# Query and key weights and constants loaded from ScalarE's queue, two context projections in front of the first transposition

## The chip, the cores and the metric

One Trainium2 chip, 8 cores. Each core runs the same program on its own sequence of a batch of eight; nothing is exchanged. The metric is the device time of the slowest core in microseconds.

## The reference

Per sequence: 256 rows, 128 features, in float32.

```python
x = x + xattn(layernorm(x), ctx, ctx, mask, ...)     # 16 heads of 8 features, scores / sqrt(8), softmax over 256 keys
x = x + ffn(layernorm(x), ...)

# ffn: 4 experts, 2730 hidden features, top 2 of 4 by the router
logits = x @ router_w
weights = softmax over the two largest logits, 0 for the other two experts
hidden = silu(x @ gate_w[e] + gate_b[e]) * (x @ up_w[e] + up_b[e])
out = sum over e of weights[:, e] * (hidden @ down_w[e] + down_b[e])
```

The inputs are x (8, 256, 128), the context (8, 256, 128), an integer mask over keys, the attention weights and the expert weights.

## The kernel before, in words

Each core loads its x, its context (already transposed by the host, features on partitions), the four attention matrices side by side in one array, and an array of constants: the identity for transpositions, selectors for head rows, and the biases of query and key.

The front goes like this. VectorE and GpSimd normalise x in two halves of 128 rows (L439 to L451, L246). TensorE transposes each half against the identity (L719), VectorE copies it from its bank to `xnT` (L474). ScalarE spreads the query and key weights to groups of heads (`wqk`, L310), keys first. TensorE then projects query and key for four groups of four heads (L714); the order of the eight projections is written out in `PROJ`, pairs of (0 for query or 1 for key, group). The first two are key projections: they need the context and the key weights, and neither x nor the constants. The first query projection covers only the first 128 rows; its other half follows later (L748). ScalarE (L319) and VectorE (L461) bring each result to the form in which the scores take it; GpSimd or VectorE separate the heads (L193).

Eight units of attention follow (two halves of rows times four groups): scores on TensorE (L764), mask and maximum on VectorE (L516), exponentials on ScalarE (L339), transposition (L776) and weighing of values (L792) on TensorE. Output projection, residual and the second normalisation close the attention. The feed-forward part runs 44 steps, each a pair of chunks of 128 hidden features of one expert. Every product there is made of three, from high and low parts (L895, L896, L898 for gate and up, L915, L916, L922 for down); the high parts of the weights are made on ScalarE (L416), the low ones on GpSimd (L281).

All loads are issued by SP, one after the other, in the order written down: x, query and key weights, context, constants, first mask half, value weights, second mask half, biases, then the expert weights into a ring of six buffers. All engines work through their instructions in the order written; they meet at semaphores. `s_wqkv`, `s_ctx` and `s_cst` count the landings of the weights, the context and the constants.

TensorE begins with a row of products on a constant tile, `keep_warm` (L724), whose results nobody reads; their number is `FRONT_WARM`. Then it waits for the spread key weights and the context, projects, waits for the constants, and transposes (L727 to L737).

Of the kernel before, what the change touches and what calls it, by code (L numbers as in the profile page):

```python
# [37 lines left out]

PROJ = [(1, 0), (1, 1), (0, 0), (0, 1), (1, 2), (0, 2), (1, 3), (0, 3)]
DIRECT = 2  # L40
FRONT_WARM, EARLY_WARM, TAIL_WARM = 14, 2, 8


C_ID, C_LO, C_HEAD, C_GE, C_GT, C_N = 0, P, P + 2, P + 6, P + 22, P + 38
# [3 lines left out]
def need(engine, sem, value):  # L48

    if value > 0:  # L50
        engine.wait_ge(sem, value)


def program(nc, x, ctxT, mask, wts, wo_heads, bv, bo, consts, wpair, wlast, biases, dbT, router, shares, out):
    ctx = ExitStack()
    with ctx:
        def sb(name, shape, dt=F32):
            return ctx.enter_context(nc.sbuf_tensor(name, shape, dt))

        def sem(name):  # L60
            return ctx.enter_context(nc.semaphore(name))


        cst = sb("cst", [P, C_ALL])
        ident = cst[:, C_ID:C_ID + P]
        w4 = sb("w4", [P, 4, P])
# [71 lines left out]
        s_x, s_cst, s_wqkv, s_wv, s_ctx = (sem("x_loaded"), sem("cst_loaded"), sem("wq_wk_loaded"),  # L138
                                            sem("wv_loaded"), sem("ctx_loaded"))
# [35 lines left out]
        def expert_of(m):  # L175
            return divmod(m, PAIRS)

        def blocks(m):

            return (3 * P, 5 * P) if expert_of(m)[1] == PAIRS - 1 else (4 * P, 6 * P)  # L180
# [5 lines left out]
        def width(n, g):  # L186

            return P if (n, g) == (0, 0) else S
# [9 lines left out]
        @block.sync  # L198
        def _(sp):
            sp.dma_start(x0[:, :, :], x.rearrange("(t p) c -> p t c", p=P)).then_inc(s_x, 16)  # L200
            sp.dma_start(w4[:, 0:2, :], wts[:, 0:2, :]).then_inc(s_wqkv, 16)
            sp.dma_start(ctx_sb[:, :], ctxT).then_inc(s_ctx, 16)
            sp.dma_start(cst[:, :], consts).then_inc(s_cst, 16)
            by_tile = mask.rearrange("(t p) k -> p t k", p=P)
            sp.dma_start(mask_sb[:, 0, :], by_tile[:, 0, :]).then_inc(s_mask, 16)
            sp.dma_start(w4[:, 2:3, :], wts[:, 2:3, :]).then_inc(s_wv, 16)
            sp.dma_start(mask_sb[:, 1, :], by_tile[:, 1, :]).then_inc(s_mask1, 16)
            sp.dma_start(bv_sb[:, :], bv.partition_broadcast(P)).then_inc(s_bv, 16)
            sp.dma_start(bo_sb[:, :], bo.partition_broadcast(P)).then_inc(s_bo, 16)
            for m in range(STEPS):  # L210
                if m == 2:
                    sp.dma_start(w4[:, 3:4, :], wts[:, 3:4, :]).then_inc(s_wo_in, 16)
                    sp.dma_start(wo_sb[:, :, :], wo_heads).then_inc(s_wo_in, 16)
                    sp.dma_start(wbias[:, :, :, :], biases).then_inc(s_ffnc, 16)
                    sp.dma_start(db_sb[:, :], dbT).then_inc(s_ffnc, 16)
                    sp.dma_start(rw[:, :], router).then_inc(s_ffnc, 16)
                if m == SHARES_AT:

                    sp.wait_ge(s_mixT, 1)
                    sp.dma_start(shares, mixT[:, :]).then_inc(s_shares, 16)  # L220
                    sp.wait_ge(s_shares, 16)
                    sp.dma_start(mixb[:, :, :, :].rearrange("p t e n -> p (t e n)"),
                                 shares.rearrange("r n -> (r n)").partition_broadcast(P)).then_inc(s_mixb, 16)
                e, pair = expert_of(m)

                need(sp, s_w, m - RAW_RING + 1)
                source = wlast[e] if pair == PAIRS - 1 else wpair[e, pair]
                sp.dma_start(wraw[m % RAW_RING][:, 0:blocks(m)[1]], source).then_inc(s_raw[m % RAW_RING], 16)
            sp.wait_ge(s_add, E)
            sp.dma_start(out, acc[:, :]).then_inc(s_out, 16)  # L230
            sp.wait_ge(s_out, 16)
# [70 lines left out]

        @block.scalar
        def _(act):
            act.wait_ge(s_pset, 2)
            act.activation(preload[:, 0:1], one[:, :], ACT.Exp)

# [403 lines left out]
        def _(pe):  # L711
            def project(n, g):
                moving, w = ctx_sb if n else xnT, width(n, g)
                pe.matmul(proj_bank[n, g][:, 0:w], wqk[:, n, g, :, :].rearrange("p q c -> p (q c)"), moving[:, 0:w],  # L714
                          start=True, stop=True).then_inc(s_proj, 1)

            def transpose_xn(t):
                pe.wait_ge(s_xn, t + 1)
                pe.transpose(xnT_bank[:, t * P:(t + 1) * P], xn[:, t, :], ident).then_inc(s_tx, 1)  # L719
# [9 lines left out]
            pe.wait_ge(s_wqk, 1)  # L729
            pe.wait_ge(s_ctx, 16)  # L730
            project(*PROJ[0])
            pe.wait_ge(s_cst, 16)
            transpose_xn(0)
            project(*PROJ[1])
            pe.wait_ge(s_xnT, 1)
            transpose_xn(1)
            pe.wait_ge(s_wqk, 2)  # L737
# [304 lines left out]
```

## Time and profile before

| | us |
|---|---|
| median of 3 runs | 140.53 |
| lowest, highest | 140.01, 140.56 |
| profiled execution, span of the slowest core (core 3) | 138.8 |
| spans of the eight cores | 136.8 to 138.8 |

The profiled execution's own time from outside is not among the three; the median lies 1.7 us over its span. The span runs from the first to the last instruction of a core. TensorE is busy for 92% of it, ScalarE 83%, VectorE 78%, GpSimd 72%. The first ten microseconds differ from core to core, as loads land at different times and TensorE's clock is not the same everywhere.

### The profile page before, as it was taken

What the parts mean: (1) busy time and instruction counts of PE and PEld (TensorE: products, weight loads), DVE (VectorE), ACT (ScalarE), POOL (GpSimd) and SP (SyncE); (2) the same over time, 40 slices, a digit from 0 to 9 for tenths busy, and PEclk for the clock granted to TensorE, in tenths of its full rate; (3) what the DMA queues carried; (4) which work ended last, traced back from release to release, by engine and by line L of the source; (5) the groups of instructions that cost most, each with busy time, mean ns of one, the idle gap of its engine ahead of it and who ended that gap; (6) DMA issues with size and microseconds to landing.
All of it is one profiled execution on the core that took longest, in us unless ns stands there. A gap on an engine that the chain in (4) does not pass through costs nothing.

```text
span 138.8 us, 3209 instructions; the slowest of 8 cores (136.8 to 138.8 us)
## 1 busy us (share of the span) xinstructions
PE 127.7 (92%) x1095; PEld 119.4 (86%) x1095; DVE 108.0 (78%) x284; ACT 115.3 (83%) x250; POOL 99.6 (72%) x74
## 2 busy tenths in 40 slices
PE   7399599999799999958999999999999999999990
PEld 5277488887499989958999999999999999999980
DVE  1369999995637999999566869978976877997782
ACT  4358999986389989939699999999999999999550
POOL 3436699992238988965788897899797899889200
PEclk9999999999999999996899999999999999999999
DMA  4839930433003567573479766757656767300001
GB/s 57 186 58 279 314 150 0 112 115 120 0 5 113 116 213 194 161 211 116 115 159 316 209 165 200 214 142 197 187 171 205 196 166 214 101 0 0 5 0 38
DMA packets 8800, 19.14 MB, mean 138 GB/s; under 512 B 1224, under 2 KB 3024, under 8 KB 8784
## 3 DMA queue, kind: packets, MB, share of 16 engines
q1 hardware_dynamic: 8784, 18.94, 48.6%
q8 instruction: 9, 0.15, 0.5%
q14 instruction: 7, 0.06, 0.1%
HBM read 18.80 MB, written 0.14 MB: 136 GB/s over the span
## 4 chain that ended last, share of the span: by engine, by line
PE 70%; DVE 13%; ACT 7%; issue 3%; DMA 3%; POOL 1%; SPq 0%; DVEq 0%; ACTq 0%
PE bank L895 12%; PE bank L896 12%; PE bank L898 12%; PE bank L922 6%; PE bank L916 6%; PE bank L915 6%; PE bank L776 5%; PE bank L792 3%; ACT gact L394 3%; DMA w<-in_wts 3%; PE bank L764 2%; DVE hlo L681 2%; DVE bank L664 2%; PE bank L714 2%; ACT whi L416 2%
## 5 line engine op out<-in xcount | busy, mean ns | idle before, releaser
L281 POOL TENSOR_TENSOR wlo<-wraw,whi 128x768 fp32r<-128x768 f32 (+1 forms) x44 | 80.9, 1840 | 17.0 <-ACT whi L416 15.8
L895 PE MATMUL bank<-xhi,whi 128*128 128x256 f32 x172 | 49.5, 288 | 2.4 <-DVE hlo L681 2.0
L664 DVE SCALAR_TENSOR_TENSOR bank<-bank,wbias,gact 128x256 f32<-128x256 f32 x84 | 37.2, 487 | 17.9 <-ACT gact L394 16.4
L896 PE MATMUL bank<-xhi,wlo 128*128 128x256 f32 x172 | 48.9, 284 | 0.0
L898 PE MATMUL bank<-xlo,whi 128*128 128x256 f32 x172 | 48.6, 283 | 0.0
L394 ACT ACTIVATE gact<-bank,wbias 128x256 f32<-128x256 f32 x88 | 37.1, 479 | 5.4 <-PE bank L898 4.4
L895 PEld LDWEIGHTS bank<-xhi,whi 128*128 128x128 f32 x172 | 33.0, 192 | 3.2 <-DVE hlo L681 2.4
L416 ACT ACTIVATE whi<-wraw 128x768 fp32r<-128x768 f32 (+1 forms) x41 | 34.7, 847 | 0.0
L898 PEld LDWEIGHTS bank<-xlo,whi 128*128 128x128 f32 x172 | 33.0, 192 | 0.0
L896 PEld LDWEIGHTS bank<-xhi,wlo 128*128 128x128 f32 x172 | 32.9, 191 | 0.0
L681 DVE TENSOR_TENSOR hlo<-bank,hhi 128x512 fp32r<-128x512 f32 x40 | 27.3, 683 | 0.2
L410 ACT ACTIVATE hhi<-bank 128x512 fp32r<-128x512 f32 x40 | 24.2, 604 | 3.2 <-DVE bank L664 2.6
L915 PE MATMUL bank<-hhi,whi 128*128 128x256 f32 x84 | 22.3, 286 | 0.0
L916 PE MATMUL bank<-hhi,wlo 128*128 128x256 f32 x84 | 22.3, 285 | 0.0
L922 PE MATMUL bank<-hlo,whi 128*128 128x256 f32 x84 | 17.5, 287 | 0.1
L916 PEld LDWEIGHTS bank<-hhi,wlo 128*128 128x128 f32 x84 | 16.2, 193 | 0.0
L915 PEld LDWEIGHTS bank<-hhi,whi 128*128 128x128 f32 x84 | 16.2, 193 | 0.0
L922 PEld LDWEIGHTS bank<-hlo,whi 128*128 128x128 f32 x84 | 13.4, 194 | 0.3 <-DVE hlo L681 0.3
L339 ACT ACTIVATE prob<-bank,negtop 128x256 f32<-128x256 f32 x32 | 13.3, 502 | 0.0
L516 DVE CUSTOM_DVE_ANT_0 bank<-bank,maskb 128x256 f32<-128x256 f32 x32 | 12.7, 453 | 0.0
L193 POOL TENSOR_TENSOR qhead<-qkpack,cst 128x512 fp32r<-128x512 f32 x7 | 7.1, 1043 | 4.8 <-DVE qkpack L461 4.8
L776 PE MATMUL bank<-cst,prob 128*128 128x128 f32 x64 | 9.5, 274 | 0.0
(121 smaller groups left out, 142.5 us busy)
## 6 DMA issues: line engine op xcount, KB each, us to landing
wraw<-in_wpair SPq DMA_DIRECT2D x40, 384.0 KB, 4.0
wraw<-in_wlast SPq DMA_DIRECT2D x4, 320.0 KB, 3.6
mixb<-shares SPq DMA_DIRECT2D x1, 512.0 KB, 4.8
mask_sb<-in_mask SPq DMA_DIRECT2D x2, 128.0 KB, 3.8
x<-in_x SPq DMA_DIRECT2D x1, 128.0 KB, 2.3
w<-in_wts SPq DMA_DIRECT2D x1, 128.0 KB, 4.2
ctx_sb<-in_ctxT SPq DMA_DIRECT2D x1, 128.0 KB, 4.1
w<-in_wts SPq DMA_DIRECT2D x2, 64.0 KB, 5.8
```

What stands on the lines that cost most here:

```text
L281: pool.tensor_tensor(lo[:, 0:w], raw[:, 0:w], hi[:, 0:w].bitcast(F32), ALU.subtract).then_inc(s_w, 1)
L394: ins = act.activation(gact[m % 2][0:rows, c * S:(c + 1) * S], gate_bank[m % 2][0:rows, c * S:(c + 1) * S], ACT.Silu, bias=wbias[0:rows, e ...
L410: act.activation(hhi[m % HID_RING][:, :], up_bank[m % UP_RING][:, :], ACT.Copy).then_inc(s_hhi, 1)
L416: act.activation(whi[m % SPLIT_RING][:, 0:w], wraw[m % RAW_RING][:, 0:w], ACT.Copy).then_inc(s_wha, 1)
L664: ins = dve.scalar_tensor_tensor(out=dst, in0=src, scalar=bias, in1=gate, op0=ALU.add, op1=ALU.mult)
L681: dve.tensor_tensor(hlo[m % HID_RING][:, :], up_bank[m % UP_RING][:, :], hhi[m % HID_RING][:, :].bitcast(F32), ALU.subtract).then_inc(s_hl ...
L895: pe.matmul(dst, hi, xhi[:, :], start=True, stop=False)
L896: pe.matmul(dst, lo, xhi[:, :], start=False, stop=False)
L898: return pe.matmul(dst, hi, xlo[:, :], start=False, stop=True)
L915: pe.matmul(dst, hi[:, at[c]], high[c], start=(pair, c) == (0, 0), stop=False)
L916: pe.matmul(dst, lo[:, at[c]], high[c], start=False, stop=False)
L922: ins = pe.matmul(dst, hi[:, at[c]], low[c], start=False, stop=False)
```

## The change

The loads of the query and key weights and of the constants are issued from ScalarE's queue, in front of everything that ScalarE does. SP issues the rest in the same order as before. On TensorE the second projection moves ahead of the wait for the constants and the first transposition. The warming at the start has 13 products where it had 14.

```diff
-FRONT_WARM, EARLY_WARM, TAIL_WARM = 14, 2, 8
+FRONT_WARM, EARLY_WARM, TAIL_WARM = 13, 2, 8
...
         def _(sp):
             sp.dma_start(x0[:, :, :], x.rearrange("(t p) c -> p t c", p=P)).then_inc(s_x, 16)
-            sp.dma_start(w4[:, 0:2, :], wts[:, 0:2, :]).then_inc(s_wqkv, 16)
             sp.dma_start(ctx_sb[:, :], ctxT).then_inc(s_ctx, 16)
-            sp.dma_start(cst[:, :], consts).then_inc(s_cst, 16)
...
         def _(act):
+            act.dma_start(w4[:, 0:2, :], wts[:, 0:2, :]).then_inc(s_wqkv, 16)
+            act.dma_start(cst[:, :], consts).then_inc(s_cst, 16)
             act.wait_ge(s_pset, 2)
             act.activation(preload[:, 0:1], one[:, :], ACT.Exp)
...
             pe.wait_ge(s_wqk, 1)
             pe.wait_ge(s_ctx, 16)
             project(*PROJ[0])
+            project(*PROJ[1])
             pe.wait_ge(s_cst, 16)
             transpose_xn(0)
-            project(*PROJ[1])
             pe.wait_ge(s_xnT, 1)
             transpose_xn(1)
```

## Rows read from the trace of the kernel before

**Rows 1.** The page: head.
```profile
span 138.8 us, 3209 instructions; the slowest of 8 cores (136.8 to 138.8 us)
```

**Rows 2.** Spans of the cores and mean granted TensorE clock.
```profile
core 0: 136.8 us, clock 0.996
...
core 2: 137.0 us, clock 0.988
core 3: 138.8 us, clock 0.988
```

**Rows 3.** Core 3, the chain that ended last: start us, us, what.
```profile
1.21 4.24 DMA w<-in_wts
5.47 0.64 ACT wqk L310
...
8.66 0.44 PE bank L714 x2
```

**Rows 4.** Core 3, timeline: start us, us, engine, line, out<-in [idle before <-releaser].
```profile
0.72 1.28 ACT L306 ACT_TABLE_LOAD   x1 [0.72 <-PEq L1034]
0.73 0.42 SPq L200 DMA_DIRECT2D x<-in_x  x1
0.88 3.17 PE L724 MATMUL bank<-warm 128*128 128x256 bf16 x14 [0.88 <-POOL warm L236]
1.21 0.45 SPq L201 DMA_DIRECT2D w<-in_wts  x1
1.71 0.42 SPq L202 DMA_DIRECT2D ctx_sb<-in_ctxT  x1
2.17 0.43 SPq L203 DMA_DIRECT2D cst<-in_consts  x1
3.07 0.29 DVE L439 BATCH_NORM_STATS2 stat<-x 128x6 f32<-128x128 f32 x1 [3.07 <-DMA x<-in_x]
5.00 0.35 DVE L451 TENSOR_SCALAR xn<-x,mv,rstd 128x128 f32<-128x128 f32 x1 [0.17 <-POOL rstd L246]
6.15 1.22 PE L714 MATMUL bank<-ctx_sb,wqk 128*128 128x256 f32 x2 [2.11 <-ACT wqk L310]
7.17 0.42 PE L719 MATMUL bank<-cst,xn 128*128 128x128 f32 x1
7.38 1.06 PE L714 MATMUL bank<-ctx_sb,wqk 128*128 128x256 f32 x2
8.45 0.64 PE L714 MATMUL bank<-xnT,wqk 128*128 128x128 f32 x2
37.58 0.39 PE L895 MATMUL bank<-xhi,whi 128*128 128x256 f32 x1 [0.37 <-ACT xhi L359]
```

**Rows 5.** Core 0, timeline.
```profile
3.79 1.15 ACT L310 ACTIVATE wqk<-w 128x512 f32<-128x512 f32 x2 [1.57 <-DMA w<-in_wts]
5.06 1.19 PE L714 MATMUL bank<-ctx_sb,wqk 128*128 128x256 f32 x2 [1.01 <-ACT wqk L310]
7.33 0.63 PE L714 MATMUL bank<-xnT,wqk 128*128 128x128 f32 x2
37.12 0.39 PE L895 MATMUL bank<-xhi,whi 128*128 128x256 f32 x1 [0.37 <-ACT xhi L359]
```

**Rows 6.** Core 2, timeline.
```profile
5.47 0.67 PE L714 MATMUL bank<-ctx_sb,wqk 128*128 128x256 f32 x2 [1.42 <-ACT wqk L310]
5.98 0.27 PE L719 MATMUL bank<-cst,xn 128*128 128x128 f32 x1
6.87 0.39 PE L714 MATMUL bank<-xnT,wqk 128*128 128x128 f32 x2
35.83 0.39 PE L895 MATMUL bank<-xhi,whi 128*128 128x256 f32 x1 [0.37 <-ACT xhi L359]
```

**Rows 7.** Core 3, a stretch: us, busy of PE, PEld, DVE, ACT, POOL, PEclk, DMA, GB/s.
```profile
2.75:3.00 0.25, 0.25 (x4) 0.16 (x2) 0.00 (x0) 0.00 (x0) 0.00 (x0) 1.00 0.00 0
```

**Rows 8.** Core 5, timeline.
```profile
4.52 1.15 ACT L310 ACTIVATE wqk<-w 128x512 f32<-128x512 f32 x2 [2.30 <-DMA w<-in_wts]
```

## The prediction

> **What bounds the kernel now.** I read the page, the cores, the chain, and the first ten microseconds of several cores side by side. The slowest core spans 138.8 us [rows 1]. The cores' spans run from 136.8 to 138.8, and what separates them is to be seen [rows 2]. The chain opens with the load of the query and key weights, issued second by SP at 1.21 and landed 4.24 us later on this core; behind it come ScalarE's spread of the key weights and the projections [rows 3]. From 9 us on the chain is engine work whose length does not depend on the loads. The first product of the feed-forward part starts at 37.58 on core 3, 37.12 on core 0, 35.83 on core 2 [rows 4 to 6]; the rest of the span is 138.8 - 37.58 = 101.2 on core 3, 137.0 - 35.83 = 101.2 on core 2, 136.8 - 37.12 = 99.7 on core 0 [rows 2]. So a microsecond won in the front is a microsecond of the span, as long as it is won on the slowest core, and the part behind can be up to 1.5 shorter by luck of the core.
>
> Two things decide the front. One is when the first projection can start: 6.15 on core 3, 5.06 on core 0, 5.47 on core 2 [rows 4 to 6]. The other is TensorE's clock. The 14 warming products take 3.17 us, 0.226 each [rows 4]: 256 columns at the low level, 1.2 GHz, would be 0.213, so they run at the low level, and end at 4.05. (The column PEclk shows 1.00 in this time too [rows 7]; here the durations tell the level.) A projection (two passes) takes 1.02 on core 3 from 6.15 to the transposition at 7.17, and 0.51 on core 2 from 5.47 to 5.98 [rows 4, 6]: core 2 stands at 2.4 GHz already, core 3 does not, and core 0 does not (1.19 for its pair [rows 5]). That is why core 2, whose first projection starts 0.41 later than core 0's, enters the feed-forward part 1.29 earlier. After the warming core 0 paused for 1.01 us, core 2 for 1.42, core 3 for 2.11 [rows 4 to 6]: the pause alone doesn't order them, but the longest one belongs to a slow core.
>
> **The change part by part.**
> The interval I work with runs from the start of the first projection to the start of the first query projection, which the first scores need. Today, slow clock: 8.45 - 6.15 = 2.30 (core 3), 7.33 - 5.06 = 2.27 (core 0); fast: 6.87 - 5.47 = 1.40 (core 2) [rows 4 to 6].
>
> *Issues moved to ScalarE's queue.* SP issues x, weights, context, constants at 0.73, 1.21, 1.71, 2.17, 0.42 to 0.45 each [rows 4]. ScalarE's first instruction, the table load, is at 0.72 for 1.28 [rows 4], so ScalarE can issue the weights at about 0.73 (0.48 earlier) and the constants at about 1.2 (0.97 earlier), and SP the context at 1.21 (0.50 earlier). All that SP issues behind comes 0.96 earlier, masks, value weights and biases among them; on the path none of these is late, and they get no price. The two issues push the table load to about 1.7 and its end to 3.0; ScalarE then waits for the weights anyway, which land at 3.79 at the earliest of the cores I name, so they are hidden. If ScalarE's issue were to cost a whole 1.28 each, like its table load, the copy could start at 0.72 + 3 x 1.28 + 0.2 = 4.8 and the first projection at 5.5: that is the bad end.
>
> *How much earlier the loads land.* Lower bound: by their issue, 0.5. Upper bound: by their place. Between x's data and the weights' the engines move nothing: 0 GB/s from 2.75 to 3.00 [rows 7], so it is not bandwidth that the second load waits for, and two queues may wait at the same time. The weights would then be first in a queue, where x lands at 3.07 [rows 4]; the context would take the place that the weights have now, landed where the spread starts: 3.79 on core 0, 4.52 on core 5, 5.47 on core 3 [rows 3, 5, 8]. The first projection follows the spread's start by 6.15 - 5.47 = 0.68, and a context landing by at most that. So: by place about 4.0 on a usual core, about 4.6 to 4.7 on a late one (core 5's 4.52 and some 0.15); by issue alone 4.56 on core 0 and 5.67 on core 3. What counts is the latest of eight cores; I take 4.67.
>
> The Trainium skill (DMA: Bandwidth & Descriptors, section "Issuing engines are not separate DMA queues") says against this that loads issued by several engines run on the same 16 DMA engines and that only the sequencer's issue time is saved. By that rule it is the 0.5 alone, and the time is that of the second rival below; whether the rule or the place decides, no row here shows.
>
> x shares the engines with the weights now: between 0 and 0.5 us later (the distance of the two issues today), so the second normalised half ends at 5.35 [rows 4] to 5.85. The first transposition stands behind two projections and is not reached before 5.6 even at the fast clock, so x is hidden.
>
> *The second context projection in front of the first transposition.* Today it lies under VectorE's copy of the transposed half and costs nothing; the interval holds one projection (1.02) and from transposition to query projection 1.28, together 2.30. After: 1.02 + 1.06 (7.38 to 8.44, core 3) + 1.28 = 3.36 at the slow clock. At the fast clock 0.51 + 0.44 (the chain's 0.44 for two passes [rows 3]) + 0.89 (5.98 to 6.87) = 1.84. It costs thus 1.06 slow and 0.44 fast. In exchange the wait for the constants in front of the transposition goes, which core 3 does not have at all. What stands behind the transposition slips with it: on VectorE the packing of the first key group waits behind the copy of the transposed half, as today, and so does nothing new; on TensorE the value products follow the query projection and have slack. Seen alone the reordering is a loss; it can only pay if the loads come early and the clock rises.
>
> *One warming product fewer.* The warming ends 0.226 earlier, at 3.83. It is on no path while loads land later than that. Its effect, and the main term, is the pause: 1.01 on core 0 today, 4.0 to 4.7 less 3.83 = 0.2 to 0.9 after, though TensorE works from there without the waits for constants and copy. I expect the clock to rise on all cores by the time the first transposition is reached, some 3 us earlier than on core 3 today (projections still take 1.06 in pairs at 7.38 and 0.44 at 8.66 [rows 3, 4]).
>
> **The sum**, for the latest core: first projection 4.67; two projections at the slow clock, 1.02 + 1.06, end at 6.75; from there 0.89 at the fast clock: query projection at 7.64. From there to the feed-forward part core 2 takes 35.83 - 6.87 = 28.96, hence 36.6; with 101.2 behind it, 137.8. Against the profiled 138.8 that is 1.0 less. Times are taken from outside, 140.53 at the median, 1.7 over the span; the same 1.7 gives 139.5. I say 139.4, as part of the second projection may already be fast (up to 0.6).
>
> **The rivals.**
> *The clock stays low on the slowest core.* Loads as forecast, query projection at 4.67 + 3.36 = 8.03; such a core then needs 37.58 - 8.45 = 29.13 (core 3) to 37.12 - 7.33 = 29.79 (core 0), say 29.4: 37.4, span 138.6, time 140.3. For it: core 3's weights landed 1.7 us after core 0's, one late load on one of eight cores is enough, and the core with the longest pause is slow. Against it: earlier loads shorten exactly this pause.
> *The loads gain their issue time or nothing* (the data of the two queues hold each other up). The reordering then costs more than the loads give and the time goes up. With 0.48 gained: 5.67 + 3.36 + 29.13 = 38.16 on core 3, span 139.4, time 141.1. With nothing gained: 6.15 + 3.36 + 29.13 = 38.64, 139.8, 141.6. It decides as soon as the first projection of the slowest core gains less than 1.06 with the clock low. For it: all loads use the same 16 engines; against it: the pause in the traffic. This is where the Trainium skill's rule named above would end, at 141.1.
> *Better than forecast.* All loads by their place and on time (4.0 on the latest core), clock up: 4.0 + 1.02 + 1.06 + 0.89 + 28.96 = 35.9, and with the shorter part behind that core 0 has (99.7 to 101.2) a span of 135.6 to 137.1, time 137.4 to 138.8. It needs all eight cores.
>
> **Chances.** Forecast 0.47 (its own range 138.9 to 139.8), better 0.10, clock stays low on the slowest core 0.28 (139.9 to 140.9), loads earlier by their issue time at most 0.15. A difference of 0.5%, 0.7 us, is about what can be told from none. Faster takes the forecast, the better case and nothing of the others: 0.57. Same takes most of the low-clock case: 0.31. Slower: most of the last case: 0.12. The range leaves out the lower half of the better case and the top of the slow ones: 138.4 to 141.0.
>
> **What would show it.** Right: ScalarE's spread starts before 4 on most cores; first projections by 4.7 on all; the pause after the warming under 0.9; a projection pair of 0.6 instead of 1.06 before 7 us; the first feed-forward product at about 36.6 or earlier on the latest core; the part behind still 99.7 to 101.2. The table load ends at about 3. Wrong: first projection at 5 or later (place did not help); pairs of 1.06 beyond 8 us on the slowest core (clock); x landing beyond 3.6; ScalarE's issues far above 0.45 each; a slower core whose spread starts late.

## The result and the profile after

The change makes the kernel slower by a third of a percent: median 140.81 us (140.25 to 150.72, 20 runs) against 140.38 us (139.85 to 150.66, 20 runs) of the kernel before on the same chip; ratio 1.0034, 95% interval 1.0022 to 1.0045. Here and below the medians are over all runs, while a ratio and its interval leave out the disturbed runs of either kernel (near 150 us here, in some experiments from 139.4 us on), so it is the ratios that are compared. The forecast was 139.4, a gain, the range 138.4 to 141.0; the time lies in the range, the sign is the other one.

The page and the cores after (spans in us, mean granted TensorE clock), against [rows 1, 2]:

```profile
span 138.9 us, 3207 instructions; the slowest of 8 cores (136.7 to 138.9 us)
...
core 0: 136.7 us, clock 0.988
core 1: 138.9 us, clock 0.988
core 2: 137.0 us, clock 0.996
core 3: 138.5 us, clock 0.999
core 4: 138.3 us, clock 0.988
```

The spans spread over the cores as widely as before, and the slowest is 0.1 us longer. Where the spread comes from shows in the timeline of the slowest core, core 1 (start us, us, engine, line, out<-in, idle before and releaser), against [rows 4]:

```profile
0.72 0.43 ACTq L303 DMA_DIRECT2D w<-in_wts  x1
0.73 0.42 SPq L200 DMA_DIRECT2D x<-in_x  x1
0.88 2.96 PE L724 MATMUL bank<-warm 128*128 128x256 bf16 x13 [0.88 <-POOL warm L234]
1.19 0.49 ACTq L304 DMA_DIRECT2D cst<-in_consts  x1
1.71 1.28 ACT L306 ACT_TABLE_LOAD   x1 [1.71 <-PEq L1034]
4.29 1.15 ACT L310 ACTIVATE wqk<-w 128x512 f32<-128x512 f32 x2 [1.09 <-DMA w<-in_wts]
4.47 0.30 DVE L439 BATCH_NORM_STATS2 stat<-x 128x6 f32<-128x128 f32 x1 [4.47 <-DMA x<-in_x]
4.97 2.08 PE L714 MATMUL bank<-ctx_sb,wqk 128*128 128x256 f32 x4 [1.14 <-ACT wqk L310]
6.84 0.42 PE L719 MATMUL bank<-cst,xn 128*128 128x128 f32 x1
7.72 0.47 PE L719 MATMUL bank<-cst,xn 128*128 128x128 f32 x1 [0.46 <-DVE xnT L474]
7.99 0.64 PE L714 MATMUL bank<-xnT,wqk 128*128 128x128 f32 x2
37.72 0.38 PE L895 MATMUL bank<-xhi,whi 128*128 128x256 f32 x1 [0.37 <-ACT xhi L359]
```

The issues do what the diff says, and cost ScalarE nothing. But the weights, issued 0.49 us earlier, are in use at 4.29, and x, issued when it always was, at 4.47: x was in use at 3.07 on [rows 4]. The two come into use 0.18 us apart. The four passes of the two projections take 2.08 us; TensorE is at the low clock, as the row of core 3 after makes plainer still:

```profile
5.42 2.05 PE L714 MATMUL bank<-ctx_sb,wqk 128*128 128x256 f32 x4 [1.58 <-DMA ctx_sb<-in_ctxT]
...
10.97 1.06 PE L714 MATMUL bank<-ctx_sb,wqk 128*128 128x256 f32 x2
...
12.34 0.59 PE L714 MATMUL bank<-xnT,wqk 128*128 128x256 f32 x2
...
38.81 0.39 PE L895 MATMUL bank<-xhi,whi 128*128 128x256 f32 x1 [0.37 <-ACT xhi L359]
```

A pair of passes takes 1.06 at 10.97 (1.2 GHz) and 0.59 at 12.34 (2.4 GHz): this core stays at half the clock until about 12 us. One core of the eight was fast from the start, core 0, with two projections in 1.10:

```profile
4.55 1.10 PE L714 MATMUL bank<-ctx_sb,wqk 128*128 128x256 f32 x4 [0.72 <-DMA ctx_sb<-in_ctxT]
...
35.56 0.39 PE L895 MATMUL bank<-xhi,whi 128*128 128x256 f32 x1 [0.37 <-ACT xhi L359]
```

Read off the same rows of every core in each kernel's profile, one table holds the comparison (us from the span's start; lowest / mean of the middle two / highest of eight cores; x is in use when VectorE's first statistics start):

| kernel | x in use | first projection | query projection | first feed-forward product |
|---|---|---|---|---|
| before | 2.89 / 3.05 / 3.41 | 4.98 / 5.19 / 6.15 | 6.87 / 7.46 / 8.45 | 35.83 / 37.17 / 37.60 |
| after | 3.60 / 3.96 / 4.84 | 4.51 / 4.87 / 5.42 | 6.64 / 7.87 / 8.40 | 35.56 / 37.55 / 38.81 |
| two queues alone | 3.77 / 3.89 / 4.50 | 4.31 / 4.77 / 5.25 | 6.62 / 7.05 / 7.70 | 35.50 / 36.49 / 37.22 |
| new order alone | 2.82 / 3.03 / 3.30 | 5.17 / 5.43 / 5.73 | 7.00 / 8.50 / 8.84 | 36.59 / 37.93 / 39.52 |
| before, 21 warming products | 2.81 / 3.02 / 3.19 | 5.32 / 5.34 / 5.88 | 6.65 / 7.11 / 7.29 | 35.59 / 36.07 / 36.23 |

After against before: the first projection gains 0.3 in the middle, the query projection loses 0.4, and the first feed-forward product loses 0.4. That agrees with the measured loss of 0.4 to 0.5 (140.81 - 140.38, and 0.34% of 140.4). Each row is one execution, and the slowest spans of these two differ by 0.1 only; the profile of the new order alone is of the slowest of its twelve executions (142.53 against a median of 141.10).

### The profile page after: what moved, and what is told of

Same layout as the page of the kernel before. It is cut to its first block, busy times and chain, and to the rows that moved or that the text cites. A ratio compares the mean times of both kernels' runs of the same rounds, so it can differ in the third digit from the quotient of the medians.

```text
span 138.9 us, 3207 instructions; the slowest of 8 cores (136.7 to 138.9 us)
## 1 busy us (share of the span) xinstructions
PE 128.2 (92%) x1094; PEld 119.9 (86%) x1094; DVE 108.0 (78%) x284; ACT 115.4 (83%) x250; POOL 99.6 (72%) x74
## 4 chain that ended last, share of the span: by engine, by line
PE 71%; DVE 12%; ACT 7%; issue 3%; DMA 3%; POOL 1%; DVEq 0%; ACTq 0%
PE bank L895 12%; PE bank L896 12%; PE bank L898 12%; PE bank L922 6%; PE bank L916 6%; PE bank L915 6%; PE bank L776 5%; PE bank L792 3%; ACT gact L394 3%; DMA w<-in_wts 3%; PE bank L764 2%; PE bank L714 2%; DVE hlo L681 2%; DVE bank L664 2%; ACT whi L416 2%
## 5 line engine op out<-in xcount | busy, mean ns | idle before, releaser
L764 PE MATMUL bank<-qkpack,qhead 128*128 128x256 f32 x32 | 7.8, 329 | 2.0 <-POOL qhead L193 1.8
```

## The experiments

All ran against the kernel before on the same chip, eight cores. Four theories were on record. A: the order of projection and transposition is the loss. B: the queues are, as x comes late. C: the clock decides, through the pause after the warming and the missing product. D, from the second group on: x and the weights hold each other up only because they are first in two queues at once.

**Two queues alone.** The two loads on ScalarE's queue, old order, 14 products.

```diff
-            sp.dma_start(w4[:, 0:2, :], ...)
-            sp.dma_start(cst[:, :], consts)
...
+            act.dma_start(w4[:, 0:2, :], ...)
+            act.dma_start(cst[:, :], consts)
```

> Theory A (the order is the loss): the two loads on ScalarE's queue alone, with the old order of projections and transposition and 14 warming products, start the first projection some 0.3 us earlier and keep the old interval of about 2.3 us to the query projection at the slow clock: 0.2 to 0.5 us faster than before, ratio 0.997 to 0.999. Theory B (the queues are the loss): x lands 0.7 to 1.9 us later, the first transposition now waits for the normalised half, which ends at 5.5 to 6.6, and the time is 0.3 us or more above before. Rival C (the clock alone decides): no difference to before within 0.2%.

Measured: 140.30 us median against 140.52, ratio 0.9987 (0.9965 to 1.0010). The figure fits A (0.997 to 0.999) and C (within 0.2%) alike, and the interval holds "no difference"; B's time is out, though x is late as B said. The profile shows the queues' own gain, 0.4 at the first projection, and what x costs, in use at 3.77 to 4.50; core 4:

```profile
3.77 0.29 DVE L439 BATCH_NORM_STATS2 stat<-x 128x6 f32<-128x128 f32 x1 [3.77 <-DMA x<-in_x]
4.34 1.19 PE L714 MATMUL bank<-ctx_sb,wqk 128*128 128x256 f32 x2 [0.30 <-ACT wqk L310]
5.67 0.45 PE L719 MATMUL bank<-cst,xn 128*128 128x128 f32 x1
6.98 0.64 PE L714 MATMUL bank<-xnT,wqk 128*128 128x128 f32 x2
```

From first to query projection it takes 6.98 - 4.34 = 2.64, 0.35 more than the 2.27 to 2.30 of [rows 4, 5]: that is x's delay. On the other three slow cores of this run it is 0.2 or nothing; on core 3, at the high clock from the start, the interval is 6.62 - 4.31 = 2.31 against the 1.40 of [rows 6]. In the middle the 0.4 stays at the query projection.

**New order alone.** All loads on SP, 14 products.

```diff
             project(*PROJ[0])
+            project(*PROJ[1])
             pe.wait_ge(s_cst, 16)
             transpose_xn(0)
-            project(*PROJ[1])
```

> All loads on SP as before, 14 warming products, only the second context projection moved in front of the first transposition. Theory A: the interval from first projection to query projection grows from 2.3 to about 3.0 us at the slow clock, the first projection stays: 0.4 to 0.7 us slower than before, ratio 1.003 to 1.005. Theory B: the old pause for the constants hides most of it, within 0.1% of before.

Measured: 141.10 us, ratio 1.0061 (1.0037 to 1.0084). Slower, as A says, and by slightly more than its 1.003 to 1.005, which the interval overlaps; B's is out. Core 3 of this run:

```profile
5.71 2.07 PE L714 MATMUL bank<-ctx_sb,wqk 128*128 128x256 f32 x4 [1.66 <-ACT wqk L310]
7.57 0.42 PE L719 MATMUL bank<-cst,xn 128*128 128x128 f32 x1
...
8.72 0.63 PE L714 MATMUL bank<-xnT,wqk 128*128 128x128 f32 x2
```

8.72 - 5.71 = 3.01 where [rows 4] have 2.30: the order costs 0.7 us at the low clock. The wait for the constants, which I had counted as an exchange, lengthened this interval in the kernel before by 0.2 us on core 1 and 0.5 us on core 4, and on no other core.

The same profile shows that a clock once up can fall again. Core 6 does its two projections at the high clock (1.10 us from 5.37) and is back at the low one two microseconds later (columns: stretch, its length, PE busy, granted clock, DMA share, GB/s):

```profile
5.30:7.20 1.90, 1.38 (x6) 1.00 0.76 163
7.30:10.60 3.30, 3.30 (x14) 0.50 0.74 106
```

**The changed kernel with 18 products, and the kernel before with 18.** Both have 18 products where they had 13 and 14; at the low clock they end at about 4.9.

```diff
-FRONT_WARM, EARLY_WARM, TAIL_WARM = 13, 2, 8
+FRONT_WARM, EARLY_WARM, TAIL_WARM = 18, 2, 8
```

> The changed kernel with 18 warming products instead of 13: they end at about 4.95 and close the pause ahead of the projections. Theory C (the missing product and the pause keep the clock low): the clock rises by 7 us on every core, the slowest core gains 1 us or more against the changed kernel, ratio to before 0.993 to 0.996. Theory A: the order's 0.7 us stays in the path but shrinks to 0.4 at the fast clock, which gives a like figure; if instead the pause has no part in it, the time stays at 140.8 or above.

> The kernel before with 18 warming products instead of 14, ending at about 4.95, where the first projection starts at 5.0 to 5.5. If the pause after the warming keeps the clock low: the clock is up by 7 us on all cores but those with a load that is very late, and the time is 0.7 to 1.3 us below before, ratio 0.991 to 0.995. If the pause plays no part: same as before within 0.1%.

Measured: 139.52 us, ratio 0.9948 (0.9908 to 0.9987) for the changed kernel, as C and A expected, and 0.9959 (0.9925 to 0.9992) for the kernel before with 18 (median 140.56), a smaller gain than the expected 0.991 to 0.995. Both gain, and in the changed kernel the five products bring more (1.0034 to 0.9948) than either part of the change costs or brings alone. But the gain of the kernel before is not in every run: the runs behind its ratio fall into two groups of four, 138.97 to 139.57 and 140.42 to 140.78. In its profile core 7 alone, with the first projection at 5.72, is still at the low clock and enters the feed-forward part at 37.63, the other seven by 36.26.

That the pause keeps the clock low is not what these runs show. Core 7 of the changed kernel with 18 products goes from the products into the projections without a pause, and both are at the low clock:

```profile
0.88 4.02 PE L724 MATMUL bank<-warm 128*128 128x256 bf16 x18 [0.88 <-POOL warm L234]
...
4.87 2.07 PE L714 MATMUL bank<-ctx_sb,wqk 128*128 128x256 f32 x4
```

Core 1 of the next run, two queues with 18 products, pauses for 1.09 us and has the high clock; its 18 products took 3.52 us and not 4.02, so the clock had risen within them:

```profile
0.88 3.52 PE L724 MATMUL bank<-warm 128*128 128x256 bf16 x18 [0.88 <-POOL warm L234]
...
5.50 0.67 PE L714 MATMUL bank<-ctx_sb,wqk 128*128 128x256 f32 x2 [1.09 <-DMA ctx_sb<-in_ctxT]
```

More products both lengthen the busy time and shorten the pause, and no run here changes one without the other. What is shown is that with more of them more cores have the clock up at the projections.

**Two queues, old order, 18, 21 and 24 products.**

> Both loads on ScalarE's queue, old order, 18 warming products. Theory A (the order costs even when the clock is up): faster than the changed order with 18 products (139.5) by the 0.3 to 0.4 us that a second projection takes at the fast clock: 139.1 to 139.3, ratio 0.990 to 0.993. Rival (at the fast clock the order is free, since x comes late and TensorE waits for its halves anyway): 139.5, like the changed order.

> As the run with 18 products, but 21, which end at about 5.6. Clock theory: the loads that come late on one of eight cores (first projections at 5.2 to 5.5) find the clock up too, but cores with early loads now wait for TensorE up to 0.7 us. If late loads decide the slowest core: as with 18 or up to 0.4 us faster. If the start of the first projection decides: 0.3 to 0.7 us slower than with 18.

> Two queues, old order, 24 warming products, ending at about 6.3 at the low clock, earlier where it rises meanwhile. If the warming itself now stands in front of the projections: 0.3 to 0.7 us slower than with 21, 139.4 to 139.8. If the clock rises within the warming on most cores, so that the last products take half: within 0.2 us of 139.1.

Measured: 18: 139.28 us, 0.9941 (0.9915 to 0.9968); 21: 139.12 us, 0.9916 (0.9897 to 0.9935); 24: 139.48 us, 0.9919 (0.9890 to 0.9948). With 18 the ratio lies between A's 0.990 to 0.993 and the 0.9948 of the changed order with 18, and the intervals overlap: whether the order still costs at the high clock is not settled by it. 21 against 18 is as expected if the late loads decide and not the start of the first projection, though the intervals of all three overlap; past 21 nothing is won. The 24 did not lose the expected 0.3 to 0.7 by the ratio; their median is 0.4 higher, but they ran in a later group, in which the kernel before was 0.2 slower too (140.60 against 140.38 over the runs of the ratios). With 21, core 2:

```profile
0.88 4.35 PE L724 MATMUL bank<-warm 128*128 128x256 bf16 x21 [0.88 <-POOL warm L234]
5.18 0.67 PE L714 MATMUL bank<-ctx_sb,wqk 128*128 128x256 f32 x2
6.78 0.39 PE L714 MATMUL bank<-xnT,wqk 128*128 128x128 f32 x2
```

21 products in 4.35 us are 0.207 each where 13 and 14 take 0.23: the last of them run at the high clock already, so the clock rises inside the warming and a longer warming costs less than its count says.

**Only the constants on ScalarE's queue.** Weights stay on SP, old order, 14 products.

```diff
-            sp.dma_start(cst[:, :], consts).then_inc(s_cst, 16)
...
+            act.dma_start(cst[:, :], consts).then_inc(s_cst, 16)
```

> Only the constants on ScalarE's queue; x, weights and context on SP as before; old order; 14 warming products. Theory D (x and the weights, first in two queues at once, hold each other up): x lands at 2.8 to 3.4 again and the weights at 3.7 to 4.5; the context still lands at 4.8 or later, so the first projection stays at 5.0 to 5.5; only the wait for the constants goes: 0 to 0.3 us faster than before. Rival (any second queue delays x): x lands at 3.6 or later here too.

Measured: 140.71 us, ratio 1.0028 (1.0006 to 1.0051), slower. Theory D falls: x is in use at 3.45 to 4.09, without the weights beside it. And the context comes later: first projections at 5.39 to 6.29, in the middle 5.6 against 5.2, all of them at the low clock. Core 5:

```profile
3.94 0.29 DVE L439 BATCH_NORM_STATS2 stat<-x 128x6 f32<-128x128 f32 x1 [3.94 <-DMA x<-in_x]
...
5.66 1.19 PE L714 MATMUL bank<-ctx_sb,wqk 128*128 128x256 f32 x2 [1.61 <-DMA ctx_sb<-in_ctxT]
```

Both ways of using the second queue that were tried delay x; the weights alone on it were not tried. With the constants on it the context, issued by SP as before, comes later as well.

**The changed kernel with 14 products.**

> The changed kernel with its warming back at 14 products. Clock theory: one product of 0.23 us shortens the pause by a quarter; the clock rises early on one or two more cores; 0 to 0.3 us faster than the changed kernel, ratio to before 1.001 to 1.003. Theory A: the order's cost is untouched, so not faster than before in any case. If the missing product were the whole cause: ratio 1.000 or below.

Measured: 140.62 us, ratio 1.0020 (1.0000 to 1.0040), as C and A say: by the figures the one product is worth 0.2 us, and the interval overlaps that of the changed kernel, so it may be nothing. It is hardly the whole cause, though the interval just reaches 1.000. The two other parts alone, 0.9987 and 1.0061, multiply to 1.0048, which their intervals reconcile with this run: the loss is the order's, and the queues give back little of it or nothing.

**Order and queues at the high clock.** The kernel before, and the changed kernel, with 21 products.

> The kernel before with 21 warming products, all loads on SP. If the clock is the gain and the queues bring no more than 0.3 us: 139.2 to 139.6, ratio 0.992 to 0.995, at most 0.4 us behind the two queues with 21. If the queues' earlier weights are what lets the long warming pay: 140 or above.

> The changed kernel with 21 warming products; differs from the 139.12 run (two queues, 21) by the order alone, now at the high clock. If a second projection in front of the transposition costs its 0.44 us there: 139.4 to 139.7. If x is so late that TensorE waits for it anyway (halves end at 5.1 to 6.3, projections of both groups end at about 6.2): 139.1 to 139.3.

Measured: kernel before with 21: 139.02 us, ratio 0.9868 (0.9816 to 0.9920), better than the expected 0.992 to 0.995; changed kernel with 21: 139.55 us, ratio 0.9908 (0.9876 to 0.9939), against 0.9916 for two queues in the old order. So with the clock up the queues bring nothing that could be measured, and the order's cost is no longer to be told from nothing: over the runs of the ratios the medians are 139.30 and 139.12, in groups whose kernel before differs by as much (140.60 and 140.38). The kernel before with nothing but seven more warming products is 1.3% faster than without them, by the interval's near end 0.8%. (Its ratio rests on five runs; all six, averaged, give 138.92 against 140.61, or 1.2%.) Its cores, and core 2, the slowest, at the warming and the projections:

```profile
core 0: 135.3 us, clock 1.000
core 1: 135.6 us, clock 0.998
core 2: 137.0 us, clock 0.998
core 3: 135.7 us, clock 0.999
...
0.88 4.66 PE L724 MATMUL bank<-warm 128*128 128x256 bf16 x21 [0.88 <-POOL warm L236]
5.33 1.06 PE L714 MATMUL bank<-ctx_sb,wqk 128*128 128x256 f32 x2
6.40 0.77 PE L714 MATMUL bank<-ctx_sb,wqk 128*128 128x256 f32 x2
7.24 0.39 PE L714 MATMUL bank<-xnT,wqk 128*128 128x128 f32 x2
```

The first pair takes 1.06, the second 0.77, the third, of half the width, 0.39: the clock rises between 6.40 and 7.17, even on the core that is last. All eight enter the feed-forward part between 35.59 and 36.23.

The 1.3% is not the front alone. In the profiles of all kernels here, a core that drops to the low clock for a stretch in the middle needs 101.1 to 101.3 us behind the front, and its mean granted clock is 0.988 or less; the others stand at 0.994 and above and need 99.6 to 100.8. (Only core 6 of the new order alone, which dropped in the front, has a low mean and a short rest.) By this sign 383 of the 536 cores in the runs of the kernel before that the ratios use dropped, and 7 of 40 with 21 products; with two queues and 21 products 20 of 48. So a part of the gain, and perhaps the whole difference between 0.9868 and 0.9916, lies in the middle of the kernel. Why a longer warming should change that is open.

## Why the prediction was wrong, step by step

- **Which interval counts.** Right. The time from the first projection to the query projection, and a microsecond of the front as a microsecond of the span, carry the result: 0.4 lost in the middle of the cores at the first feed-forward product, 0.4 to 0.5 measured.
- **ScalarE's issues.** Right: 0.43 and 0.49 us, table load from 1.71, over at 2.99, hidden.
- **How early the loads land.** Mis-sized. I let the context take the place that the weights had and set the latest core's first projection at 4.67; measured are 4.51 to 5.42. The gain is 0.32 in the middle, less than the 0.5 by which weights and context are issued earlier; ScalarE starts on the weights at 3.78 in the middle, 0.1 earlier than before. The latest core gains 0.73, but the 6.15 before was one late load in one profile: with the loads untouched and the new order alone the latest is 5.73. The Trainium skill (DMA: Bandwidth & Descriptors, section "Issuing engines are not separate DMA queues") says that only the issue time is saved, and the trace agrees in so far as in the middle nothing beyond it was won. A quarter microsecond without traffic [rows 7] was no evidence that two loads can wait side by side.
- **x is between 0 and 0.5 later.** Mis-sized: 0.9 in the middle, and 4.84 on the latest core against 3.41. On the seven slow cores of the changed kernel it does not decide, since two slow projections cover it. That it is hidden at the fast clock too was wrong: core 0 takes 6.64 - 4.55 = 2.09 where I had 1.84. In the old order it takes back between nothing and 0.4 us on slow cores and 0.65 to 0.93 on the four fast ones.
- **The order costs 1.06 at the low clock.** Right in sign, too large: 3.0 against 2.3, so 0.7. The two projections reach the transposition in 6.84 - 4.97 = 1.87 and not 2.08, and from there it is 1.15 and not 1.28. I had added rows that overlap. The price at the fast clock, 0.44, was right by luck: I read it off the chain's piece at 8.66 [rows 3], which is the query projection of half the width, still at the low clock. Core 2 with the new order alone takes 1.83 against 1.40, so 0.43.
- **The clock rises on all cores by the first transposition.** This is the step that failed, and with it the sign. Seven of eight cores take 2.04 to 2.08 for the two projections, three of them still run 1.06 per pair at 10.5 to 11.0. The pause that was to bring the clock up shrank less than forecast, to 0.67 to 1.58 us (0.72 on core 0, 1.58 on core 3) from 0.93 to 2.11 before; the shortened warming itself takes back 0.2. Nor does the pause order the cores: core 2 is slow after 0.67, and the experiments have a slow core without any pause and a fast one after 1.09. I had a row that says so: core 0, slow after a pause of 1.01, beside core 2, fast after 1.42 [rows 5, 6]. With the clock up, by 21 products, the changed kernel does reach the forecast's region: 139.55 us, ratio 0.9908.
- **The rival of the low clock.** I gave it 0.28 and 140.3, with the latest core at 4.67; with 5.42 and 3.0 the same sum gives 8.4 + 29.4 + 101.2 = 139.0 in span, against 138.9. The 8.4 is what core 3 shows, but that the total agrees is luck: core 3 needs 38.81 - 8.40 = 30.4 for the second term and 99.7 for the third, and the 138.9 is core 1's.
- **The part behind is 99.7 to 101.2.** Right (99.6 to 101.2 after), and here it evens the cores out. After the change the three cores that enter last have the short one (core 3: 138.5 - 38.81 = 99.7), four of the other five the long one (core 1: 138.9 - 37.72 = 101.2). The difference is a stretch at the low clock in the middle, on core 1 and not on core 3 (columns as above; core 1 first, then core 3):

```profile
62.00:64.00 2.00, 0.98 (x8) 1.00 0.80 214
64.00:65.00 1.00, 1.00 (x9) 0.75 0.16 61
65.00:68.00 3.00, 3.00 (x16) 0.52 0.37 107
```

```profile
62.00:64.00 2.00, 0.24 (x3) 1.00 0.73 194
64.00:65.00 1.00, 0.90 (x8) 1.00 0.62 237
65.00:68.00 3.00, 3.00 (x28) 1.00 0.24 51
```

Core 1 ran 16 products in 3 us where core 3 ran 28. Both had stood idle for part of the time before (core 1 from 61 to 62, core 3 from 62 to 64). Why one falls and the other does not, these rows do not show.

What stays open: whether it is the longer busy time or the shorter pause that brings the clock up; whether the kernel before or the two-queue kernel is better with 21 products; and how the loads of a second queue delay x.

## What to carry to other kernels

Price a reordering at the clock that the rows show at that place, and count a rise of TensorE's clock on all cores only if something in the rows orders the cores that have it: core 2 was fast after a pause of 1.42, core 0 slow after 1.01, so a shorter pause was no ground for it. Try a warming that lasts until the latest core's loads land, not the usual one's: the products cost nothing while TensorE waits, and here seven of them were worth more (1.3%) than all rearranging of loads and order. Before counting what a second queue brings early at the head of a kernel, look for what it delays: here it brought the first projection 0.4 us forward and x 0.8 us back.

## What was not expected of the hardware

- Two loads issued at 0.72 and 0.73 from two queues, the weights and x, come into use about 0.2 us apart, at 3.42 to 4.84. With all loads on one queue x came at 2.89 to 3.41. Another small load (91 KB) from the second queue does the same: 3.45 to 4.09.
- With 14 warming products six of eight cores are still at 1.2 GHz in the first projections; with 21 the spread of the eight cores' entry into the feed-forward part shrinks from 1.8 us (35.83 to 37.60) to 0.6 (35.59 to 36.23).
- A clock that has risen can fall again within the front: with the new order alone, core 6 ran two projections at the high clock from 5.37 and stood at 0.50 of it from 7.30 to 10.60.
